# Attention and routed experts on one core: the output projection and the gate logits moved into the attention, two blocks projected in front of it instead of three

## The chip, the cores and the metric

The kernel runs on one core of a Trainium2 chip. Its time is that of one execution on the device in microseconds (us). Engines are PE (matrix products), ACT (ScalarE), DVE (VectorE), POOL (GpSimd) and SP (which here only issues DMAs). Each runs its own list of instructions in order; semaphores order the engines against each other.

## The reference, cut to what matters

x has 2 batches of 2048 tokens of 256 numbers, 4096 tokens in all.

```
h = layernorm(x)
q, k, v, g = h Wq.T, h Wk.T, h Wv.T, h Wg.T      # 16 query heads, 4 key heads, of 16
q, k = rotary(rms_norm(q)) * q_gain, rotary(rms_norm(k))
y = (softmax1 - lambda * softmax2)(causal, q k) (v * sigmoid(g))
x = x + y Wo.T                                   # output projection
xf = layernorm(x)
logits = xf gate_w.T                             # 16 experts, top 2 of the 2 best groups
x = x + sum of the 2 chosen experts + shared experts
```

## The kernel before, in words

The tokens are cut into 8 blocks of 512 (4 tiles of 128); blocks 0 to 3 are batch 0. The kernel is a sequence of stages, and each ends before the next begins on an engine: `project`, `attend`, `finish`, `route`, `experts`, combine.

`project` makes q, k, v, g of the first PRE = 3 blocks: LayerNorm, transposes of x on PE, products of 128x448 per tile (q, k, v, g side by side), RMS norm, rotary turn (half of it on POOL), transposes back. The result is split in two rounded parts ("parts"), which SP writes to DRAM, block after block; with block 0 there, SP issues the loads of the rows for the first two attention steps (`load_rows`, 16 DMAs a step).

`attend` has 32 steps, one for each batch, query block J = 0 to 3 and key head k. A step has 5, 13, 21 or 29 units for J = 0, 1, 2, 3; there are 544. In unit t, PE makes the scores of unit t (L827), ACT takes two exponentials of 128x1024 (L594), DVE cuts the causal squares where the unit lies on the diagonal (`cut`, L636, 5 units of each step), and PE makes the values of unit t-2 (L852). PSUM has 8 banks: three pairs for scores (`S_BUFS`), one for the sum of values, one spare. At a step's end DVE copies the sum out (L642), PE turns it in the spare bank (`turn`, L863), and DVE normalises it into Y (L650 to L664).

Blocks 3 to 7 are projected inside `attend`, by a table that names the step in which each begins. Their LayerNorm and norms are DVE's; PE's products stand at fixed units, two consecutive units of every three holding one whole 128x448 product of a tile (L883), behind the scores and the values of that unit; all use the spare bank, in one order (`place`). POOL writes their parts to DRAM.

```
FIRST_STEPS = {PRE + x: n for x, n in enumerate((8, 10, 12, 14, 24))}
at_unit |= {("qkvg", i, t): first[n] + 11 + 3 * t for t in range(BT)}
```

`finish` does the rest of the attention block for all 8 blocks in a loop: x is loaded again, Y turned (L1090), output projection (L1098), residual sum (L1048), LayerNorm with ACT's square root, the normalised x turned (L1107, kept in XT for the shared experts) and written to DRAM (`xn_rows`, by POOL), gate logits (L1116). The load of all expert weights W, 6930 KB, is SP's last DMA in `attend`, and `finish`'s own constants are issued behind it on the same queue.

`route` (mostly DVE) chooses experts and slots from the logits; `experts` and the combine follow. The kernel has a second branch of `attend` for large gains (`bounded` is false), which doesn't run with this data.

Of the kernel before, what the change touches and what calls it, by code (L numbers as in the profile page):

```python
# [28 lines left out]
P = 128  # L29
# [21 lines left out]
PRE = 3  # L51
# [51 lines left out]

def project(nc, w, W, X, V, psum, q_parts, k_parts, rows, rows_in, consts, const_src, consts_in, bounded, flag_rdy):

    with ExitStack() as ctx:
# [33 lines left out]
        outq = own("p_outq", [P, PARTS, 2, BLK], F32R)  # L140
        outk = own("p_outk", [KV, PARTS, BLK], F32R)
# [4 lines left out]
        x_in = [sem(f"p_x_in{i}") for i in range(PRE)]  # L146
# [4 lines left out]
        tr_rdy, hi_rdy, lo_rdy, parts_out = sem("p_tr_rdy"), sem("p_hi_rdy"), sem("p_lo_rdy"), sem("p_parts_out")  # L151
# [17 lines left out]

        block = ctx.enter_context(nc.Block())  # L170

        @block.sync
        def _(sp):
            for i in range(PRE):
                sp.dma_start(X[:, i * BT:(i + 1) * BT, :], x_dram[:, i * BT:(i + 1) * BT, :]).then_inc(x_in[i], 16)
# [17 lines left out]
            sp.wait_ge(parts_out, 16 + PRE * OUT_DMAS * 16)  # L193

        @block.gpsimd
        def _(pool):
# [3 lines left out]
            for h in range(2):  # L200
                at = V_AT[h] + 2 * HALF + h
                nc.gpsimd.memset(v5[:, :, at:at + 1], 1.0).then_inc(v_set, 1)
            pool.wait_ge(const_in, 16 * CONSTS)
# [10 lines left out]
        def _(act):  # L214
# [6 lines left out]
            for dst, src in zip(consts, const_src):  # L221
                act.dma_start(dst[:], src).then_inc(consts_in, 16)
# [41 lines left out]
            step(0, first=True)  # L264
            step(PRE - 2, left=1)
# [4 lines left out]
        def _(dve):  # L270
# [92 lines left out]
            step(0, first=True)  # L363
            step(PRE - 2, left=1)
            step(PRE - 1, left=0)
            take_low(PRE - 1)

        @block.tensor
        def _(pe):
# [40 lines left out]
            for i in range(1, PRE - 1):  # L410
                step(i)
            step(PRE - 1, last=True)
            transpose_f(PRE - 1)


def attend(nc, w, W, V, Y, psum, q_parts, k_parts, rows, rows_in, consts, const_in, bounded_flag, flag_rdy, weights_in):

    with ExitStack() as ctx:
# [6 lines left out]
        general = carve(W[:].rearrange("p e n -> p (e n)"))  # L425
# [27 lines left out]
        FIRST_STEPS = {PRE + x: n for x, n in enumerate((8, 10, 12, 14, 24))}  # L453
        at_unit = {("turn", n): last[n] + TURN for n in range(len(STEPS))}
        for i, n in FIRST_STEPS.items():
            at_unit |= {("x", i, c): first[n] + 6 + 2 * c for c in range(DC)}
            at_unit |= {("qkvg", i, t): first[n] + 11 + 3 * t for t in range(BT)}
            at_unit |= {("f", i, g): first[n + 1] + 11 + 2 * g for g in range(3)}
        uses = sorted(at_unit, key=lambda use: at_unit[use])
        place = {use: x for x, use in enumerate(uses)}  # L460
        late = sorted(FIRST_STEPS)

        chunks_upto = [2 * sum(len(chunks_of(J)) for _, J, _ in STEPS[:n]) for n in range(len(STEPS) + 1)]

        cap, ident, lam, identb, mask = consts
        probs = sb("a_probs", [P, P_BUFS, 2, BLK])
# [6 lines left out]
        chunkmax = general([P, MAXES, BPB])  # L473
        negmax = general([P, MAXES])
        maxpart = general([P, PARTS, MAXES], F32R)
        maxT = general([MAXES, PARTS, P], F32R)

        p_x, p_xn = general([P, BT, DIM]), general([P, BT, DIM])
        p_xnT = general([P, DC, BLK])
        p_stats, p_mv = general([P, BT, 6]), general([P, BT, 2])  # L480
        p_var, p_rstd, p_half = general([P, BT]), general([P, BT]), general([P, BT * NORMED])
        p_raw = general([P, BT, COLS])
        p_ra = general([P, BT, QK])
        p_ss, p_rr = general([P, BT * NORMED]), general([P, BT * NORMED])
        p_qn, p_rb, p_f = (general([P, BT, QK]) for _ in range(3))
        p_sg = general([P, BT, KV])
        p_wt = general([P, DC, COLS])
        p_rot = general([P, TILES, 2 * HD])
        p_gain = general([P, HEADS])
        p_outq = sb("a_outq", [P, PARTS, 2, BLK], F32R)  # L490
        p_outk = sb("a_outk", [KV, PARTS, BLK], F32R)
        b_const_in, b_x_in, spare_rdy, spare_used = (sem("b_" + n) for n in ("const_in", "x_in", "spare_rdy", "spare_used"))
        b_step, b_raw, b_exp, b_qn, b_rb, b_v = (sem("b_" + n) for n in ("step", "raw", "exp", "qn", "rb", "v"))
        b_lo, b_out = sem("b_lo"), sem("b_out")
        B_CONSTS, OUT_DMAS = 4, 2 * len(Q_SLOTS) + len(K_SLOTS)
        RSQRT_STEPS = 2 + 3 * 3
        XN_STEP = 1 + 2 + RSQRT_STEPS + 1
        F_STEP = XN_STEP + 1 + 2 + RSQRT_STEPS + 1 + 1 + 1
        B_STEPS = F_STEP + 2 + 3

# [3 lines left out]
        cut_rdy, ot_rdy = sem("a_cut_rdy"), sem("a_ot_rdy")  # L504
        norm_step = sem("a_norm_step")
        ROWS_IN = 2 * (REP + REP) * 16

        maxt = psum[0:MAXES, 0, 0:PARTS * P].rearrange("m (a q) -> m a q", a=PARTS)
        V4 = V[:].rearrange("p (t k c) -> p t k c", k=KV_HEADS, c=VC2)

        def is_bounded(eng):

            eng.wait_ge(flag_rdy, 1)
            return eng.value_load(bounded_flag[0:1, 0:1], min_val=0, max_val=1)
# [4 lines left out]
        def _(sp):  # L519
            rot_src = w["rot"].rearrange("(t p) n -> p t n", p=P)  # L520
            for dst, src in ((p_wt, w["w_qkvg"].rearrange("(c p) n -> p c n", p=P)),
                             (p_gain, w["q_gain"].partition_broadcast(P)),
                             (p_rot[:, 0:TILES // 2, :], rot_src), (p_rot[:, TILES // 2:TILES, :], rot_src)):
                sp.dma_start(dst, src).then_inc(b_const_in, 16)
            x_dram = w["x"].rearrange("b (t p) d -> p (b t) d", p=P)
            for n in range(2, len(STEPS)):
                b, J, k = STEPS[n]
                sp.wait_ge(s_rdy, PAIRS * first[n - 1])
                if b * BPB + J in late:
                    sp.wait_ge(b_out, (late.index(b * BPB + J) + 1) * OUT_DMAS * 16)  # L530
                load_rows(sp, rows, q_parts, k_parts, n, rows_in)
                for i in late:
                    if FIRST_STEPS[i] == n:
                        if i > PRE:
                            sp.wait_ge(spare_rdy, place["x", i - 1, 0] + 1)
                        sp.dma_start(p_x, x_dram[:, i * BT:(i + 1) * BT, :]).then_inc(b_x_in, 16)
            sp.wait_ge(b_out, len(late) * OUT_DMAS * 16)
            sp.wait_ge(s_rdy, PAIRS * UNITS)
            sp.dma_start(W[:], w["experts"].rearrange("e p n -> p e n")).then_inc(weights_in, 16)

        @block.gpsimd
        def _(pool):
            pool.wait_ge(b_const_in, 16 * B_CONSTS)
            for x, i in enumerate(late):
                pool.wait_ge(b_qn, x + 1)
                heads = "p t (h d) -> p t h d"
                qn, rb = p_qn.rearrange(heads, d=HD), p_rb.rearrange(heads, d=HD)
# [5 lines left out]
                done.then_inc(b_rb, 1)  # L553
                b, tok = i // BPB, slice(i % BPB * BLK, (i % BPB + 1) * BLK)
                for c in range(2):
                    pool.wait_ge(b_lo, x * 3 + c + 1)
                    for slot, part in enumerate(Q_SLOTS):
                        nc.gpsimd.dma_start(q_parts[b, c * 16:(c + 1) * 16, slot, :, tok],
                                            p_outq[:, part, c, :].bitcast(F32)).then_inc(b_out, 16)
                pool.wait_ge(b_lo, x * 3 + 3)  # L560
                for slot, part in enumerate(K_SLOTS):
                    nc.gpsimd.dma_start(k_parts[b, :, slot, :, tok], p_outk[:, part].bitcast(F32)).then_inc(b_out, 16)

        @block.scalar
        def _(act):
            within = is_bounded(act)

            def bring_maxima(n, h):

                act.wait_ge(mt_rdy, n * 2 + h + 1)  # L570
                nc.scalar.copy(maxT, maxt).then_inc(mt_sb, 1)
# [6 lines left out]
            def all_units(bounded):  # L578
                for t, (n, pieces) in enumerate(units):
# [3 lines left out]
                    for x, i in enumerate(late):  # L583
                        if t == first[FIRST_STEPS[i] + 1] + 2:
                            act.wait_ge(b_raw, (x + 1) * BT)
                            nc.scalar.activation(p_sg, p_raw[:, :, QK + KV:COLS], ACT.Exp,
                                                 scale=-1.0).then_inc(b_exp, 1)
# [9 lines left out]
            with act.If(within < 1):  # L597
                all_units(bounded=False)
# [4 lines left out]
        def _(dve):  # L603
# [3 lines left out]
            within = is_bounded(dve)  # L607
            NORM_STEPS, MAX_STEPS = 4, 2

            def find_maxima(n, h):  # L610
# [9 lines left out]
                nc.vector.tensor_reduce(negmax, chunkmax[:, :, 0:J + 1], AX.X, ALU.max,  # L620
                                        negate=True).then_inc(max_step, 1)
                dve.wait_ge(max_step, (n * 2 + h) * MAX_STEPS + 1)
                nc.vector.tensor_copy(maxpart[:, 0, :], negmax).then_inc(max_step, 1)
                dve.wait_ge(max_step, (n * 2 + h) * MAX_STEPS + 2)
                nc.vector.tensor_tensor(maxpart[:, 1, :], negmax, maxpart[:, 0, :].bitcast(F32),
                                        ALU.subtract).then_inc(mp_rdy, 1)

            def cut(t):

                n, pieces = units[t]  # L630
                for g in range(PAIRS):
                    u = t * PAIRS + g
                    dve.wait_ge(exp_rdy, u + 1)
                    for h, i, lo, at in pieces:
                        square = probs[:, u % P_BUFS, :, at:at + P]
# [8 lines left out]
            def normalise(n):  # L644

                b, J, k = STEPS[n]
                at = n * NORM_STEPS
# [3 lines left out]
                dve.wait_ge(norm_step, at + 1)  # L651
# [4 lines left out]
                dve.wait_ge(norm_step, at + 2)  # L656
# [4 lines left out]
                y = Y[:, b * KV_HEADS + k, J * BT:(J + 1) * BT, :, :].rearrange("p t h c -> p (t h) c")  # L661
                nc.vector.tensor_tensor(y[:, :, 0:HALF], normed[:, :, 0, :], normed[:, :, 1, :],
# [1135 lines left out]
```

## Time and profile before

| | us |
|---|---|
| median of 3 runs (1539.54 to 1540.91) | 1539.78 |
| profiled execution: its time | 1543.3 |
| profiled execution: span, granted clock 0.941 on the mean | 1541.6 |
| first exponential | 110.76 |
| last exponential ends | 1141.9 |
| last logits, end of `finish` | 1237.0 |
| `route` ends, first expert | 1301 |
| combine begins | 1444 |

The span is that of the instructions; the time of the execution has a little around it. Starts are counted from the span's start.

### The profile page before, as it was taken

How to read it: one execution, taken by the hardware profiler on the slowest of the kernel's cores; microseconds unless marked ns; L12 is line 12 of the kernel's file. 1: busy time of each engine (PE TensorE's matmuls, PEld its weight loads, DVE VectorE, ACT ScalarE, POOL GpSimd, SP SyncE). 2: the span in 40 equal slices, each digit the busy share in tenths (PEclk: the TensorE clock that was granted, in tenths of full speed). 3: DMA queues.
4: the chain of work that ended last, by engine and by line, in shares of the span. 5: the costliest groups of instructions: out<-in, count | busy, mean ns of one | idle time of the engine just before them, and what ended most of it. 6: DMA issues, size and time to landing. Idle time of an engine off the chain costs nothing. (4 is left out here: it accounts for less than half of the span.)

```text
span 1541.6 us, 27183 instructions
## 1 busy us (share of the span) xinstructions
PE 1244.9 (81%) x9887; PEld 543.5 (35%) x9888; DVE 677.2 (44%) x1740; ACT 1198.3 (78%) x1431; POOL 219.1 (14%) x236
## 2 busy tenths in 40 slices
PE   3518888899898898888898888888857828999897
PEld 2203222222222222232222222222216727888554
DVE  3617334554616316454336222110214587666366
ACT  2329999998999999999999999999964401888310
POOL 2100000110202002000002000000000001555475
PEclk9759999999999999999999999999988855999999
DMA  2354142243504402232314233311045210555544
GB/s 74 114 172 126 54 103 63 69 124 82 138 1 115 105 1 84 73 106 83 87 38 121 58 69 69 69 31 39 1 152 183 76 66 21 154 160 153 107 144 139
DMA packets 80893, 139.72 MB, mean 91 GB/s; under 512 B 24976, under 2 KB 49296, under 8 KB 78608
## 3 DMA queue, kind: packets, MB, share of 16 engines
q1 hardware_dynamic: 62512, 100.79, 24.1%
q0 software_dynamic: 12864, 36.19, 8.7%
q10 hardware_dynamic: 5408, 1.26, 0.4%
q8 instruction: 71, 1.16, 0.3%
q14 instruction: 38, 0.31, 0.1%
HBM read 98.34 MB, written 39.85 MB: 90 GB/s over the span
## 5 line engine op out<-in xcount | busy, mean ns | idle before, releaser
L594 ACT ACTIVATE a_probs<-psum 128x1024 f32<-128x1024 f32 x1088 | 1006.2, 1096 | 24.4 <-PE psum L827 23.5
L852 PE MATMUL psum<-a_probs,V 128*32 128x512 f32 (+3 forms) x5120 | 581.9, 540 | 7.2 <-DVE a_outT L642 2.6
L827 PE MATMUL psum<-q_rows,k_rows 32*128 32x512 f32 (+3 forms) x2560 | 276.5, 447 | 150.8 <-ACT a_probs L594 132.9
L636 DVE TENSOR_TENSOR a_probs<-a_probs,a_cap 128x256 f32<-128x256 f32 x512 | 200.4, 429 | 450.1 <-ACT a_probs L594 448.0
L827 PEld LDWEIGHTS psum<-q_rows,k_rows 32*128 32x128 f32 x2560 | 116.4, 183 | 546.8 <-ACT a_probs L594 468.1
L852 PEld LDWEIGHTS psum<-a_probs,V 128*32 128x32 f32 x5120 | 111.6, 108 | 163.0 <-issue 120.5
L1424 ACT COPY work<-W 128x770 f32 x80 | 66.7, 834 | 81.0 <-DVEq L1452 62.4
L549 POOL TENSOR_TENSOR W<-W 128x640 f32<-128x640 f32 x10 | 22.1, 2234 | 675.5 <-DVE W L730 675.5
L1414 POOL DMA_INDIRECT work<-xn_rows,token x80 | 75.7, 946 | 118.6 <-POOLq L1147 64.5
L1507 PE MATMUL psum<-e_xsT,work 128*128 128x128 f32 x640 | 89.0, 283 | 0.5 <-issue 0.3
L1507 PEld LDWEIGHTS psum<-e_xsT,work 128*128 128x128 f32 x640 | 79.3, 195 | 5.7 <-issue 3.2
L1586 ACT ACTIVATE c_act<-psum,W 128x512 f32<-128x512 f32 x16 | 11.0, 687 | 76.8 <-PE psum L1640 76.8
L1640 PE MATMUL psum<-XT,W 128*128 (+1 forms) x128 | 60.2, 616 | 3.3 <-DVEq L1595 3.3
L981 POOL DMA_DIRECT2D xn_rows<-f_xn x8 | 6.1, 762 | 379.1 <-DVE f_xn L1068 379.1
L1472 DVE TENSOR_TENSOR work<-psum,work 128x256 f32<-128x256 f32 x80 | 34.0, 425 | 49.4 <-PE psum L1516 49.4
L1516 PE MATMUL psum<-work,e_hid 128*128 128x256 f32 x160 | 49.6, 392 | 0.8 <-DVE e_hid L1465 0.8
L883 PE MATMUL psum<-W 128*128 128x448 f32 x80 | 40.8, 591 | 4.5 <-DVE W L710 2.4
L642 DVE COPY a_outT<-psum 128x512 f32<-128x512 f32 x32 | 22.1, 691 | 46.0 <-PE psum L852 46.0
L1495 PE MATMUL psum<-e_ident,work 128*128 128x128 f32 x160 | 31.5, 279 | 8.0 <-DMA work<-xn_rows,token 8.0
L714 DVE COPY W<-psum 128x448 f32<-128x448 f32 x20 | 12.4, 622 | 54.9 <-PE psum L883 54.9
L1098 PE MATMUL psum<-f_wo,f_yT 128*128 128x256 f32 x128 | 34.7, 432 | 2.2 <-ACT f_yT L997 2.2
L1458 DVE COPY e_xsT<-psum 128x256 f32<-128x256 f32 x80 | 33.2, 415 | 5.8 <-PE psum L1495 5.7
(178 smaller groups left out, 1070.4 us busy)
## 6 DMA issues: line engine op xcount, KB each, us to landing
q_rows<-q_parts SPq DMA_DIRECT2D x256, 64.0 KB, 2.7
k_rows<-k_parts SPq DMA_DIRECT2D x64, 256.0 KB, 5.3
k_rows<-k_parts SPq DMA_DIRECT2D x64, 192.0 KB, 3.8
q_parts<-a_outq POOLq DMA_DIRECT2D x40, 256.0 KB, 4.1
sorted_y<-work SPq DMA_DIRECT2D x80, 128.0 KB
k_rows<-k_parts SPq DMA_DIRECT2D x64, 128.0 KB, 2.5
W<-experts SPq DMA_DIRECT2D x1, 6930.0 KB, 20.1
q_parts<-p_outq SPq DMA_DIRECT2D x24, 256.0 KB
```

The source lines that it names most:

```text
L594: nc.scalar.activation(probs[:, u % P_BUFS], psum[:, s * 2:s * 2 + 2, :], ACT.Exp, scale=SCALE).then_inc(exp_rdy, 1)
L636: done = nc.vector.tensor_tensor(square, square, cap[:, None, :].to_broadcast([P, 2, P]), ALU.min)
L827: done = nc.tensor.matmul(out[:, at:at + BLK - lo], k_rows[TILE_ROWS[head], i * P:(i + 1) * P], q_rows[TILE_ROWS[head], lo:BLK], start=(at ...
L852: done = nc.tensor.matmul(psum[head * VC:(head + 1) * VC, ACC, lo:BLK], V4[:, b * QT + i, k, V_AT[h]:V_AT[h] + VC], probs[:, u % P_BUFS, h ...
L883: done = nc.tensor.matmul(psum[:, SPARE, 0:COLS], p_xnT[:, c, t * P:(t + 1) * P], p_wt[:, c, :], start=(c == 0), stop=(c == DC - 1))
L1098: last = nc.tensor.matmul(proj[:, t, :], yT[:, c, t * P:(t + 1) * P], wo[:, c, :], start=(c == 0), stop=(c == DC - 1))
L1414: nc.gpsimd.indirect_dma_start(xs[:, t % RING, :], None, xn_rows, bass.IndirectOffsetOnAxis(ap=token[:, t:t + 1], axis=0)).then_inc(x_in[t ...
L1424: nc.scalar.copy(wt[:, r, 0:EW], W[:, bass.ds(e, 1), :])
L1472: nc.vector.tensor_tensor(ys[:, r, :], psum[:, 4 + s, 0:DIM], wt[:, r, EW:EW + DIM], ALU.add).then_inc(ys_rdy, 1)
L1507: last = nc.tensor.matmul(psum[:, 2 + s, m * ET:(m + 1) * ET], wt[:, r, a:a + INTER], xsT[:, s, c, :], start=(m == 0 and c == 0), stop=(c ...
L1516: nc.tensor.matmul(psum[:, 4 + s, 0:DIM], hid[:, s, :], wt[:, r, AT_W2:AT_W2 + DIM], start=True, stop=True).then_inc(y_rdy, 1)
L1640: last = nc.tensor.matmul(psum[:, 2 + 2 * s + m, :], W[:, EXPERTS + s, a:a + INTER], XT[:, c, bass.ds(j * BLK, BLK)], start=(c == 0), stop ...
```

## The change: a plan of pieces in the attention

Two blocks are projected in front (PRE = 2), six inside the attention, and behind each block's four steps its output projection, residual sum, second LayerNorm and gate logits stand inside the attention too. The function `finish` goes away. A function `plan()` gives every bank use of a projection or output its units: one small TensorE piece per unit, then in the unit behind the last one DVE's copy out of the bank ("take"), and a unit is used by one piece or take only. The order of projections and outputs is a list:

```diff
-PRE = 3
+PRE = 2
+BESIDE = [("projection", 2), ("output", 0), ("projection", 3), ("projection", 4), ("output", 1), ("projection", 5),
+          ("output", 2), ("projection", 6), ("output", 3), ("projection", 7), ("output", 4), ("output", 5),
+          ("output", 6), ("output", 7)]
...
+            def bank(use, t, pieces):
+                while any(x in taken for x in range(t, t + pieces + 1)):
+                    t += 1
+                taken.update(range(t, t + pieces + 1))
+                for x in range(pieces):
+                    at[use + (x,)] = t + x
+                at[use + ("take",)] = t + pieces
...
+            def projection(i, t):
+                at["moments", i], at["root", i], at["xn", i] = t, t + 1, t + 3
+                t += 4
+                for c in range(DC):
+                    t = bank(("xT", i, c), t, 1)
+                for tile in range(BT):
+                    t = bank(("qkvg", i, tile), t + (tile == 0), 4)
+                at["sigmoid", i], at["squares", i], at["sums", i], at["rms", i] = t, t, t + 1, t + 2
+                at["qn", i], at["turned", i], at["v", i], at["f", i] = t + 3, t + 4, t + 5, t + 7
+                t += 8
+                for g in range(F_GROUPS):
+                    t = bank(("fT", i, g), t, 1)
+            def output(j, t):
+                for c in range(DC):
+                    t = bank(("yT", j, c), t, 1)
+                for h in range(HALVES):
+                    t = bank(("wo", j, h), t + (h == 0), 4)
+                at["moments2", j], at["root2", j], at["xn2", j] = t, t + 1, t + 3
+                t += 4
+                for c in range(DC):
+                    t = bank(("x2T", j, c), t, 1)
+                return bank(("gate", j), t + 1, BT)
```

Pieces are: four 128x128 transposes (xT, fT, yT, x2T), half a tile's product of 128x224 (qkvg), one 128x256 product of the output projection (wo), or a tile's gate products. Inside the 544 units lie 238 of them; block 7's output, units 549 to 578, has no attention beside it. By hand through the plan, 20 takes with a piece one unit behind them fall into diagonal units.

Further parts: all 8 blocks of x are loaded once, at the start, and stay in X; Y becomes two blocks `y`; the five constants of the attention are issued by POOL, no longer by ACT; the flag `bounded` is read inside `project`; SP doesn't wait for the last parts at `project`'s end; roots of the second LayerNorm are DVE's steps; `xn_rows` goes out from inside the attention. `route` loads it back, PE turns it (L1309) and ACT copies it into XT; the load of W moves from the attention's end behind these loads.

```diff
-            for dst, src in zip(consts, const_src):
-                act.dma_start(dst[:], src).then_inc(consts_in, 16)
...
-            sp.wait_ge(parts_out, 16 + PRE * OUT_DMAS * 16)
...
+            sp.dma_start(ident[:], w["ident"]).then_inc(ident_in, 16)
+            for i in range(XN_BUFS):
+                sp.dma_start(xn[:, i], kept[i]).then_inc(xn_in[i], 16)
             for dst, src in ((bias[:], w["gate_b"].partition_broadcast(P)),
...
+            sp.dma_start(W[:], w["experts"].rearrange("e p n -> p e n")).then_inc(weights_in, 16)
```

On PE, where a tile of a late block is projected, before (L827 scores, L852 values, L883 the tile's product):

```order
L827 MATMUL psum<-q_rows,k_rows 128x512 x4
L852 MATMUL psum<-a_probs,V 32x512 x4
L883 MATMUL psum<-W 128x448
L827 MATMUL psum<-q_rows,k_rows 128x512 x4
L852 MATMUL psum<-a_probs,V 32x384 x4
L852 MATMUL psum<-a_probs,V 32x128 x4
L883 MATMUL psum<-W 128x448
L827 MATMUL psum<-q_rows,k_rows 128x512 x4
L852 MATMUL psum<-a_probs,V 32x512 x4
```

And such a tile on PE now (L941 scores, L966 values, L1000 the pieces):

```order
L966 MATMUL psum<-a_probs,V 32x512 x4
L1000 MATMUL psum<-W 128x224
L941 MATMUL psum<-q_rows,k_rows 128x512 x4
L966 MATMUL psum<-a_probs,V 32x512 x4
L1000 MATMUL psum<-W 128x224
L941 MATMUL psum<-q_rows,k_rows 128x512 x4
L966 MATMUL psum<-a_probs,V 32x384 x4
L966 MATMUL psum<-a_probs,V 32x128 x4
L1000 MATMUL psum<-W 128x224
L941 MATMUL psum<-q_rows,k_rows 128x512 x4
L966 MATMUL psum<-a_probs,V 32x512 x4
L1000 MATMUL psum<-W 128x224
```

Two products in consecutive units have become four halves in four.

On DVE, in the second half of projection 6, now (L707 cuts, L806 q and k normed, L713 copy-out of a step, L811 the turn, L853 residual sum of output 3, L816 to L820 the gate of v, L721 to L736 the step's normalisation, L827 q and k finished, L837 and L838 roundings):

```order
L806 TENSOR_TENSOR W<-W 128x1280
L713 COPY a_outT<-psum 128x512
L811 TENSOR_TENSOR W<-W 128x1280
L853 TENSOR_TENSOR X<-X,psum 128x512
L816 TENSOR_SCALAR W<-W 128x256
L817 RECIPROCAL W<-W 128x256
L820 TENSOR_TENSOR V<-W 128x8x8 x4
L721 RECIPROCAL a_inv<-psum 128x32
L724 TENSOR_TENSOR a_inv<-a_inv,a_lam 128x16
```

and its cuts right behind:

```order
L707 TENSOR_TENSOR a_probs<-a_probs,a_cap 128x2x128 x2
L827 TENSOR_TENSOR W<-W 128x4x320
L707 TENSOR_TENSOR a_probs<-a_probs,a_cap 128x2x128 x4
L837 CAST p_outq<-psum 128x512
L838 TENSOR_TENSOR p_outq<-psum,p_outq 128x512
L837 CAST p_outq<-psum 128x512
```

Before, the same work of a late block stood in a step without an output's sum (L719 to L744 the same operations, L752 and L753 roundings, L759 v):

```order
L728 TENSOR_TENSOR W<-W 128x4x16
L730 TENSOR_TENSOR W<-W 128x1280
L735 TENSOR_TENSOR W<-W 128x1280
L636 TENSOR_TENSOR a_probs<-a_probs,a_cap 128x2x128 x6
L740 TENSOR_TENSOR W<-W 128x1280
L743 TENSOR_SCALAR W<-W 128x256
L744 RECIPROCAL W<-W 128x256
```

A step's copy-out, a residual sum and the gate of v now stand between two of the large operations and the cuts.

On SP, at the start of `route`, before the list began with the row of r_bias; now it begins so:

```order
L1162 DMA r_ident<-ident 128x128
L1164 DMA work<-xn_rows 128x4x256 x4
L1168 DMA r_bias<-gate_b 128x16
L1168 DMA r_before<-before 128x16
L1168 DMA r_order<-order 128x16
L1175 DMA r_upper<-upper 128x128
```

The three constants of the choice (L1168) stand behind the identity and four loads of 512 KB.

## Rows read from the trace of the kernel before

**Rows 1.** Windows by stage: busy time of each engine, granted clock, DMA share.

```profile
330.00:1140.00 810.00, 694.33 (x6156) 201.28 (x6152) 284.99 (x718) 791.82 (x862) 43.69 (x56) 1.00 0.27 67
...
1237.00:1301.00 64.00, 33.95 (x191) 31.43 (x192) 59.69 (x186) 1.91 (x2) 0.20 (x1) 0.55 0.10 39
```

**Rows 2.** Costliest groups: busy us, mean ns, idle before and its releaser.

```profile
L594 ACT ACTIVATE a_probs<-psum 128x1024 f32<-128x1024 f32 x1088 | 1006.2, 1096 | 24.4 <-PE psum L827 23.5
...
L636 DVE TENSOR_TENSOR a_probs<-a_probs,a_cap 128x256 f32<-128x256 f32 x512 | 200.4, 429 | 450.1 <-ACT a_probs L594 448.0
...
L719 DVE TENSOR_TENSOR W<-W 128x1280 f32<-128x1280 f32 x5 | 7.4, 1480 | 0.0
```

**Rows 3.** ACT's group from 266 to 815; timeline of ACT, idle before in brackets.

```profile
L594 ACT ACTIVATE a_probs<-psum 128x1024 f32<-128x1024 f32 x567 | 526.8, 1076 | 22.4 <-PE psum L827 22.2
...
349.87 1.94 ACT L594 ACTIVATE a_probs<-psum 128x1024 f32<-128x1024 f32 x2 [1.17 <-PE psum L827]
...
356.31 1.94 ACT L594 ACTIVATE a_probs<-psum 128x1024 f32<-128x1024 f32 x2 [0.29 <-PE psum L827]
```

**Rows 4.** Timeline of PE and DVE inside the attention.

```profile
338.60 0.51 PE L827 MATMUL psum<-q_rows,k_rows 32*128 32x512 f32 x4 [0.42 <-ACT a_probs L594]
...
340.03 0.66 PE L876 MATMUL psum<-a_ident,W 128*128 128x128 f32 x4
...
340.62 0.50 PE L827 MATMUL psum<-q_rows,k_rows 32*128 32x512 f32 x4
...
347.57 0.68 DVE L710 COPY W<-psum 128x512 f32<-128x512 f32 x1
...
348.31 1.02 PE L883 MATMUL psum<-W 128*128 128x448 f32 x2 [0.82 <-DVE W L710]
...
349.26 0.51 PE L827 MATMUL psum<-q_rows,k_rows 32*128 32x512 f32 x4
```

**Rows 5.** Timeline of the start, on ACT's and SP's queues.

```profile
9.04 2.02 ACTq L222 DMA_DIRECT2D a_cap<-cap  x1
...
13.03 1.28 ACT L227 ACT_TABLE_LOAD   x1 [12.88 <-issue]
...
84.02 2.74 SPq L188 DMA_DIRECT2D k_parts<-p_outk  x4
...
103.86 0.41 SPq L524 DMA_DIRECT2D W<-w_qkvg  x1
...
110.76 1.94 ACT L594 ACTIVATE a_probs<-psum 128x1024 f32<-128x1024 f32 x2
```

**Rows 6.** Timeline of the attention's end and the finish.

```profile
1146.65 0.28 DVE L664 TENSOR_TENSOR Y<-a_normed 128x128 f32<-128x128 f32 x1
...
1161.59 1.94 PE L1090 MATMUL psum<-f_ident,f_y 128*128 128x128 f32 x8 [16.24 <-DMA f_gw<-gate_w]
...
1236.78 0.22 DVE L1035 COPY logits<-psum 128x64 f32<-128x64 f32 x1 [6.76 <-PE psum L1116]
```

**Rows 7.** Timeline, prices: root steps, moments, transposes' and gate's products.

```profile
331.50 1.40 DVE L694 BATCH_NORM_STATS2 W<-W 128x6 f32<-128x256 f32 x4
...
335.53 0.16 DVE L685 SCALAR_TENSOR_TENSOR W<-W 128x4 f32<-128x4 f32 x1
...
1171.87 3.72 PE L1098 MATMUL psum<-f_wo,f_yT 128*128 128x256 f32 x16 [1.10 <-ACT f_yT L997]
...
1233.15 3.60 PE L1116 MATMUL psum<-f_gw,f_xT 128*128 128x16 f32 x16 [1.10 <-ACT f_xT L1006]
```

**Rows 8.** Timeline of the route, and DMA issues from 1140 to 1301.

```profile
1241.36 0.69 DVE L1259 TENSOR_TENSOR Y<-Y,r_bias 128x512 f32<-128x512 f32 x1
...
1258.61 1.00 PE L1348 MATMUL psum<-r_chosen,r_ones 128*128 128x16 bf16 x32 [21.86 <-DVEq L1297]
...
W<-experts SPq DMA_DIRECT2D x1, 6930.0 KB, 20.1
...
Y<-b SPq DMA_DIRECT2D x1, 2048.0 KB, 9.6
```

More of the change, by code:

```diff
@@ L263, in _ @@
             root(1)
-            step(0, first=True)
-            step(PRE - 2, left=1)
+            step(0, first=True, left=1)
+            within["act"] = is_bounded(act)
             step(PRE - 1, left=0)
@@ L459, in attend, with plan @@
-        uses = sorted(at_unit, key=lambda use: at_unit[use])
-        place = {use: x for x, use in enumerate(uses)}
-        late = sorted(FIRST_STEPS)
-        chunks_upto = [2 * sum(len(chunks_of(J)) for _, J, _ in STEPS[:n]) for n in range(len(STEPS) + 1)]
+        chunks_upto = [2 * sum(len(chunks_of(J)) for _, J, _ in STEPS[:n]) for n in range(len(STEPS) + 1)]
+        late = list(range(PRE, BLOCKS))
+        COLS2, HALVES, F_GROUPS = COLS // 2, BT // 2, 3
+        def plan():
+            at, taken, order = {}, set(), {}
+            for n, t in enumerate(last):
+                at["turn", n] = t + TURN
+                order["turn", n] = t + TURN
+                taken |= {t + TURN, t + TURN + 1}
+            def bank(use, t, pieces):
[5 more added lines that the diff above has]
+                at[use + ("take",)] = t + pieces
+                order[use] = t
+                return t + pieces + 1
+            def projection(i, t):
[10 more added lines that the diff above has]
+                    t = bank(("fT", i, g), t, 1)
+                return t
+            def output(j, t):
[8 more added lines that the diff above has]
+                return bank(("gate", j), t + 1, BT)
+            ends = {"projection": 0, "output": 0}
+            for kind, i in BESIDE:
+                if kind == "projection":
+                    ends[kind] = projection(i, ends[kind])
+                    assert ends[kind] <= first[i * KV_HEADS - 1] + 3
+                else:
+                    ends[kind] = output(i, max(ends[kind], last[(i + 1) * KV_HEADS - 1] + TURN + 2))
+                    assert i + 2 >= BLOCKS or at["yT", i, DC - 1, "take"] <= last[(i + 2) * KV_HEADS] + TURN
+            order = sorted(order, key=lambda use: order[use])
+            return at, {use: x for x, use in enumerate(order)}, max(ends.values())
@@ L483, in attend @@
[L483 to L492, printed above, removed]
```

713 lines of the change are left out of this document (328 added, 385 removed).

## The prediction

> **What bounds the kernel now.** I read the windows by stage first. In the long stretch of the attention ACT, which takes the exponentials, is busy for 791.82 of 810 us, while PE has 694.33 and DVE 284.99 [rows 1]. The costliest groups say that ACT's 1088 exponentials cost 1006.2 us and that ACT idled only 24.4 us before them, 23.5 of it on PE's score products [rows 2]. A unit is two of them, so 2 × 0.925 = 1.85 us, and 544 units are 1006 us that the change leaves as they are. The attention gains what of the 24.4 goes away, and loses whatever makes ACT wait anew. The rest of the gain must come from what stands before the first exponential (110.76 us of it [rows 5]) and behind the last head (1146.93 to 1237.0 [rows 6]), where PE, DVE and ACT take turns and no engine is full.
>
> **Start.** Block 0's and block 1's parts go out, SP issues 32 row loads, and then block 1's parts until 84.02 + 2.74 = 86.76. Block 2 follows through the same buffer and holds the stage's end until 103.8 [rows 5]. With two blocks in front, the last thing in SP's queue is block 1's issue, and SP no longer waits for it to land. ACT also loses five DMA issues between 9.04 and 13.03, ahead of the table load that block 0's first square root waits for. POOL's queue takes them beside its memsets, which nothing waits for until the attention. I take 2.9 us of the 4 (X's five further loads share the DMA engines). So SP ends at 86.8 − 2.9 = 83.9. From the old barrier to the first exponential it was 110.76 − 103.86 = 6.9; with 0.7 for the barrier and 0.9 less for the flag, now read inside the projection, the first exponential comes at 83.9 + 0.7 + 6.0 = 90.6. **−20.2 us** (bounds: −16, if X's 4 MB delay the weights by the whole 4 us; −24, if the whole 4 us are won and the rows are issued sooner).
>
> **Attention, what it wins.** The 24.4 us of idle are mostly gaps of 0.29 to 1.17 us, one at each of 40 128x448 products: 22.2 us on score products between 266 and 815, of which 2.5 lie elsewhere, so 19.7 [rows 3]. PE needs 1.43 us for a unit's scores and values (338.60 to 340.03), so 0.42 is free under the 1.85. A 128x448 product adds 0.95 us (348.31 to 349.26) [rows 4] and overruns by 0.53; where ACT waited 0.29 for it, three score buffers had carried about 0.25 over. Half a product, taken as half the time, adds 0.48 and overruns by 0.06. Four transposes add 0.59 (340.03 to 340.62), overrun by 0.17, and no gap follows them in ACT's rows [rows 3, 4]. Of four half pieces in a row the overrun is 0.24, as much as is carried. I take 0.1 us lost for each of 38 groups of four (24 projected tiles, 14 halves of the output projection), −19.7 + 3.8 = **−15.9 us**. Ends: nothing lost (−19.7), and 0.35 for each group, if half a product takes 0.6 like the transposes (−6).
>
> **Attention, what it loses.** A copy out of the spare bank stands in DVE's queue behind the causal cuts of a diagonal unit. At 347.57 such a copy started right behind two cuts, the product that needed it came at 348.31, and ACT waited 1.17 us at 349.87 where it waited 0.29 at 356.31 [rows 3, 4]. The plan puts 20 such copies, with a piece one unit behind them, into diagonal units. At 0.65 us each (the 0.88 that the row has over its neighbour, less what half a piece leaves free) this is **+13 us**. Ends: 0.2 (+4) and 0.88 (+18).
>
> Then DVE's own load. Each step has 16 cuts at 0.43 = 6.4 us [rows 2], a copy-out of 0.7 and a normalisation of 1.5, 8.6 us together, and a step of block 0 has only 5 units, 9.3 us. What the plan adds to DVE is 17 us for the second half of a projection (five operations over 1280 columns at 1.48 [rows 2], six roundings at the 0.68 of a bank's copy [rows 4], roots of 2.35 as below, and 3 for the sigmoid's reciprocal and small ones) and 10 for an output (six copies or sums of a bank, and 5.6 for the LayerNorm as below). Most of it falls into steps of 21 or 29 units, 39 to 54 us, and fits. It doesn't in the first step of projection 2, nor where the second halves of projections 6 and 7 stand in steps of 13 units beside a copy-out and a residual sum, as the order shows. There a cut or a copy-out comes 3 to 6 us late, PE's values wait, and ACT runs dry when the six probability buffers are full. I count 3.5 + 6 + 4.5 + 4 (outputs 2 to 5) = **+18 us**. Ends: 4 (probability buffers cover it) and 40 (below). The attention thus moves by −15.9 + 13 + 18 = +15.1.
>
> **Tail.** Before, 1237.0 − 1146.9 = 90.1 us lie (1236.78 + 0.22 to 1146.65 + 0.28) between the last normalised head and the route [rows 6], 16.24 of them PE's wait, until 1161.59, for 16 KB that stood behind the 6930 KB of expert weights in SP's queue. Now only block 7's output stands there, one chain through one bank. Two transposes with copy-out cost 2 × (0.66 + 0.68 + 0.15) = 3.0 [rows 4]. Two halves of the output projection, with four products each, cost 2 × (1.9 + 0.69 + 0.15) = 5.5 (a half of the 3.72 us that a block's products took at 1171.87 [rows 7]). The LayerNorm costs 4.19 from the moments at 331.50 to the last root step's end at 335.69 (of which the roots are 2.35), 1.40 again for the normalised x, and hops: 6.0 [rows 7]. Two more transposes are 3.0, the gate 1.8 (half of 3.60) + 0.22. That is 19.7 us. The gate's products took those 3.60 us at the half clock, behind a PE that had idled 1.10 us just before [rows 7] and whose clock was 0.55 in the route behind [rows 1]. I add 2.6 for gate and transposes: 22.3 and 90.1 − 22.3 = **−67.8 us** (−70 all warm, −62 with every product at the half clock and twice the hops). The Trainium skill's "TensorE: Matmul & The Clock Gate", Part 1, says that a PE left idle falls to 1.2 GHz and returns to 2.4 under sustained work; by that the whole chain could be at the lower rate, which is the −62.
>
> **Route.** PE now turns x again, 64 transposes with ACT's copies, read back from DRAM. They are done well before the counts that started 21.6 us behind the last logits (1258.61 − 1237.0 [rows 8]). But SP issues the choice constants, which DVE needed at 1241.36, 4.4 us in, behind the identity and four loads of 512 KB. b's load of 2048 KB, as many bytes, took 9.6 us from issue to landing [rows 8], so the constants land 6 us (at the 345 GB/s of W's load) to 11 us in, not by 4.4: **+4 us** (+1 to +7; −1 if the constants overtake and the granted clock, 0.55 here before [rows 1], rises). The Trainium skill, "DMA: Bandwidth & Descriptors", section on queues, rings and completion order, has SP's descriptors consumed in ring order on each engine, which puts the constants' last bytes behind the whole 2 MB; by it the wait would be 6 us and the sum 2 us more. W's load of 20.1 us moves from the attention's end to the route's queue and lands some 40 us into its 64, hidden. Experts and combine keep their instructions.
>
> **Sum.** −20.2 + 15.1 − 67.8 + 4 = −68.9. The profiled execution has a span of 1541.6 and a time of 1543.3; it lies 3.5 above the median of 1539.78, so I subtract the same from the median: 1470.9, or **1471 us**.
>
> **Rivals.**
> *ACT never waits (1440).* The carry of 0.25 us holds every half piece and the buffers hold DVE's lateness, so attention moves by −16, as the transposes without a gap suggest [rows 3, 4]. Against it stands the copy at 347.57. Time: 1471 − 31 = 1440 (13 + 18 of DVE's lateness gone).
> *DVE becomes the bound (1510).* In all six projections the second half, and in seven outputs the LayerNorm, delay cuts as in the worst places: 6 × 6 + 7 × 3 = 57 in place of 18: 1471 + 39 = 1510. For it: DVE obeys one queue and the plan sets its work without regard to the cuts. Against: in the long stretch it is busy 35% (284.99 of 810) [rows 1].
> *Slower (1555).* The price sits in the piece, not in its columns: each of 238 pieces costs ACT what a full product did, 0.37 us (between the 0.29 at 356.31 and the mean of 19.7/40 = 0.49) [rows 3]. That is 88 us where 3.8 were taken, 1471 + 84 = 1555, and the change is lost from (3.8 + 69)/238 = 0.31 us a piece on. Against it are the transposes, whose units are pieces too and show no gap [rows 4].
> *Rows come late (1497).* One spare bank serves all pieces in one order. If an output set between two projections holds the next one back by its own 14 units, the rows of that block come 14 × 1.85 = 26 us after its step could start, and the stages in front and behind give that much back. Against it: the plan leaves 12 units (22 us) between projection 2's last copy and its first step, and 20 and more for the others.
>
> **Chances.** Forecast 0.56 (its own range 1456 to 1486), ACT never waits 0.13, DVE bound 0.20, late rows 0.06, slower 0.03, an unforeseen small change 0.02. I leave out the slower cases, the late rows and the ends of the first two rivals: 1446 to 1502. A measurement of this kernel tells 0.2%, some 3 us, from no change. Faster 0.95, same 0.01, slower 0.04.
>
> **What would show it.** The first exponential at 90 to 92; ACT's idle before its exponentials at 35 to 45 us, in gaps that begin behind copies in diagonal units and behind cuts, and none in quiet units with one half piece; 20 to 24 us from the last normalised head to the first reduction of the route; a wait of DVE for the bias constants of about 4 us; W landed before the experts. It is wrong if ACT's idle before exponentials is under 15 us, or over 65, or if PE waits for rows at a step's start.

## The result, and the profile after

The changed kernel takes 1524.2 us (median of 4, 1520.39 to 1524.88) against 1540.35 of the kernel before: a ratio of 0.988, 95% interval 0.987 to 0.990. That is faster by 16 us; the forecast was 69. The profiled execution has a span of 1523.1 and took 1524.88. Cut at the first exponential, the last, the last logits and the end of the route, the two profiles differ so:

| us | before | now | moved | forecast |
|---|---|---|---|---|
| to the first exponential | 110.8 | 88.7 | −22.0 | −20.2 |
| first to last exponential | 1031.1 | 1091.8 | +60.7 | +15.1 |
| to the last logits | 95.1 | 31.0 | −64.1 | −67.8 |
| route | 63.7 | 71.5 | +7.8 | +4 |
| experts and combine | 240.9 | 240.0 | −0.9 | 0 |

The front and the tail came nearly as forecast; 46 of the 50 us that are missing are in the attention. The page's group of the exponentials, which answers to [rows 2]:

```profile
L666 ACT ACTIVATE a_probs<-psum 128x1024 f32<-128x1024 f32 x1088 | 1021.0, 1047 | 69.7 <-PE psum L941 58.6
```

ACT idled 69.7 us before them where it had idled 24.4, and its busy time rose by 15 (1006.2 to 1021.0): a unit's two exponentials take 1.94 us behind a gap and 1.85 in a long row, where each overlaps the one before it. So a gap costs ACT more than its idle time. Most gaps are small: of 189 in the trace, 143 are under 0.2 us, 10.9 us together. The timeline of PE where a tile is projected (L941 scores, L966 values, L1000 a half product) answers to [rows 4]:

```profile
164.41 1.06 PE L966 MATMUL psum<-a_probs,V 128*32 128x512 f32 x8
165.41 0.65 PE L1000 MATMUL psum<-W 128*128 128x224 f32 x2
165.99 0.51 PE L941 MATMUL psum<-q_rows,k_rows 32*128 32x512 f32 x4
166.43 1.06 PE L966 MATMUL psum<-a_probs,V 128*32 128x512 f32 x8
167.42 0.65 PE L1000 MATMUL psum<-W 128*128 128x224 f32 x2
```

From a half product to the next scores it is 0.58 us, not 0.48, and a unit with one is 2.01 us (165.41 to 167.42) where ACT needs 1.85. Whole products had 0.95. The timeline of all engines in the second half of projection 2, beside output 0 (L707 cuts, L806 and L811 q and k, L847 copy of y's transpose, L983 transposes, L966 values):

```profile
193.38 1.43 DVE L707 TENSOR_TENSOR a_probs<-a_probs,a_cap 128x256 f32<-128x256 f32 x4
...
194.96 1.07 PE L966 MATMUL psum<-a_probs,V 128*32 128x384 f32 x16 [1.57 <-DVE a_probs L707]
194.98 1.49 DVE L806 TENSOR_TENSOR W<-W 128x1280 f32<-128x1280 f32 x1
...
196.51 1.49 DVE L811 TENSOR_TENSOR W<-W 128x1280 f32<-128x1280 f32 x1
...
198.03 0.69 DVE L847 COPY W<-psum 128x512 f32<-128x512 f32 x1
...
198.87 1.08 PE L983 MATMUL psum<-a_ident,W 128*128 128x128 f32 x4 [2.84 <-DVE W L847]
199.57 1.75 DVE L817 RECIPROCAL W<-W 128x256 f32<-128x256 f32 x1
...
199.88 0.80 PE L941 MATMUL psum<-q_rows,k_rows 32*128 32x512 f32 x4
...
200.61 1.94 PE L966 MATMUL psum<-a_probs,V 128*32 128x512 f32 x8
200.78 1.94 ACT L666 ACTIVATE a_probs<-psum 128x1024 f32<-128x1024 f32 x2 [5.20 <-PE psum L941]
```

Read it from the bottom. ACT idled 5.20 us for scores. PE had them in its list behind two transposes for output 0, and the second waited 2.84 us for DVE to copy the first out of the spare bank. DVE had that copy behind two operations of 1.49 us, which belong to projection 2 and which PE didn't wait for. Before that PE had waited 1.57 us for the cuts. Behind the waits PE's own instructions are slow: 1.94 for values that take 1.06. The windows give the granted clock of two such stretches and of the tail:

```profile
180.00:213.00 33.00, 25.81 (x230) 9.02 (x230) 25.87 (x55) 25.42 (x29) 5.77 (x5) 0.90 0.16 48
...
872.00:923.00 51.00, 40.75 (x334) 12.89 (x332) 28.49 (x70) 40.58 (x44) 9.42 (x15) 0.90 0.42 107
...
1181.00:1212.00 31.00, 16.71 (x68) 12.01 (x68) 12.00 (x39) 0.00 (x0) 0.75 (x1) 0.65 0.05 17
```

The first two have 0.90, where the long stretch of [rows 1] had 1.00; the tail has 0.65. At the start (ACT, SP, ACT), answering to [rows 5]:

```profile
9.50 1.28 ACT L235 ACT_TABLE_LOAD   x1 [9.35 <-issue]
...
79.70 3.04 SPq L197 DMA_DIRECT2D k_parts<-p_outk  x4
...
88.73 3.85 ACT L666 ACTIVATE a_probs<-psum 128x1024 f32<-128x1024 f32 x4
```

The table load begins 3.5 us earlier, and block 1's parts end at 82.7. The tail (L736 normalisation, L1027 output projection, L1041 gate, L874 logits), answering to [rows 6] and [rows 7]:

```profile
1185.33 0.28 DVE L736 TENSOR_TENSOR W<-a_normed 128x128 f32<-128x128 f32 x1
...
1189.13 3.78 PE L1027 MATMUL psum<-W 128*128 128x256 f32 x8 [0.78 <-DVE W L847]
...
1207.71 3.60 PE L1041 MATMUL psum<-o_gw,W 128*128 128x16 f32 x16 [0.78 <-DVE W L871]
1211.34 0.22 DVE L874 COPY logits<-psum 128x64 f32<-128x64 f32 x1 [3.69 <-PE psum L1041]
```

From the normalised head to the logits it is 26.0 us (1185.61 to 1211.56). Each half of the output projection took 3.7 us and not 1.9: it too ran at the half clock. And the route, DVE and PE, answering to [rows 8]:

```profile
1214.58 0.69 DVE L1210 TENSOR_REDUCE r_mx<-logits 128x32 f32<-128x512 f32 x1 [3.01 <-PEq L428]
1224.76 0.69 DVE L1217 TENSOR_TENSOR flat<-flat,r_bias 128x512 f32<-128x512 f32 x1 [6.27 <-DMA r_order<-order]
1236.62 6.06 PE L1309 MATMUL psum<-r_ident,work 128*128 128x128 f32 x32 [11.15 <-DMA work<-xn_rows]
1242.52 0.95 PE L1316 MATMUL psum<-r_chosen,r_ones 128*128 128x16 bf16 x32
```

DVE waited 6.27 us for the choice constants.

### The profile page after: what moved, and what is told of

It reads as the page before. It is cut to its first block and busy times, and to the rows that moved or that the text cites. A ratio compares the mean times of both kernels' runs of the same rounds, so it can differ in the third digit from the quotient of the medians.

```text
span 1523.1 us, 27358 instructions
## 1 busy us (share of the span) xinstructions
PE 1283.7 (84%) x10047; PEld 565.1 (37%) x10048; DVE 721.9 (47%) x1892; ACT 1173.7 (77%) x1391; POOL 228.1 (15%) x253
## 3 DMA queue, kind: packets, MB, share of 16 engines
q1 hardware_dynamic: 61072, 98.17, 23.2%
q10 hardware_dynamic: 4688, 1.06, 0.3%
## 5 line engine op out<-in xcount | busy, mean ns | idle before, releaser
L666 ACT ACTIVATE a_probs<-psum 128x1024 f32<-128x1024 f32 x1088 | 1021.0, 1047 | 69.7 <-PE psum L941 58.6
L966 PE MATMUL psum<-a_probs,V 128*32 128x512 f32 (+3 forms) x5120 | 592.3, 549 | 21.0 <-DVE a_outT L713 8.7
L941 PE MATMUL psum<-q_rows,k_rows 32*128 32x512 f32 (+3 forms) x2560 | 280.2, 452 | 89.3 <-ACT a_probs L666 62.7
L707 DVE TENSOR_TENSOR a_probs<-a_probs,a_cap 128x256 f32<-128x256 f32 x512 | 198.2, 428 | 329.3 <-ACT a_probs L666 325.5
L941 PEld LDWEIGHTS psum<-q_rows,k_rows 32*128 32x128 f32 x2560 | 117.2, 185 | 373.8 <-ACT a_probs L666 278.5
L966 PEld LDWEIGHTS psum<-a_probs,V 128*32 128x32 f32 x5120 | 113.0, 109 | 179.8 <-issue 128.4
L983 PE MATMUL psum<-a_ident,W 128*128 128x128 f32 (+1 forms) x248 | 42.9, 298 | 37.3 <-DVE W L865 12.3
L1000 PE MATMUL psum<-W 128*128 128x224 f32 x192 | 62.0, 405 | 1.8 <-DVE W L790 1.5
L635 POOL DMA_DIRECT2D xn_rows<-W x8 | 6.3, 791 | 381.2 <-DVE W L865 381.2
L983 PEld LDWEIGHTS psum<-a_ident,W 128*128 128x128 f32 (+1 forms) x248 | 27.5, 145 | 82.3 <-issue 54.4
L1000 PEld LDWEIGHTS psum<-W 128*128 128x128 f32 x192 | 28.6, 188 | 76.2 <-issue 71.6
L1027 PE MATMUL psum<-W 128*128 128x256 f32 x128 | 46.6, 458 | 3.5 <-DVE p_outk L838 1.2
```

What stands on the lines that cost most here:

```text
L666: nc.scalar.activation(probs[:, u % P_BUFS], psum[:, s * 2:s * 2 + 2, :], ACT.Exp, scale=SCALE).then_inc(exp_rdy, 1)
L707: done = nc.vector.tensor_tensor(square, square, cap[:, None, :].to_broadcast([P, 2, P]), ALU.min)
L941: done = nc.tensor.matmul(out[:, at_:at_ + BLK - lo], k_rows[TILE_ROWS[head], i * P:(i + 1) * P], q_rows[TILE_ROWS[head], lo:BLK], start=( ...
L966: done = nc.tensor.matmul(psum[head * VC:(head + 1) * VC, ACC, lo:BLK], V4[:, b * QT + i, k, V_AT[h]:V_AT[h] + VC], probs[:, u % P_BUFS, h ...
L983: done = nc.tensor.transpose(psum[0:src.shape[2], SPARE, k * P:(k + 1) * P], src[:, k, :], ident[:])
L1000: done = nc.tensor.matmul(psum[:, SPARE, h * COLS2:(h + 1) * COLS2], p_xnT[:, c, k * P:(k + 1) * P], p_wt[:, c, h * COLS2:(h + 1) * COLS2] ...
```

## The experiments

Theories. **1:** a copy behind a diagonal unit's cuts holds PE's next piece. **2:** DVE's long operations are late, and PE's pieces, values and scores stand behind them in one list. **3:** a piece costs ACT what it overruns. In the results, "attention" is the time from the first to the last exponential in one execution, 1091.8 us in the changed kernel; choice_first and route2, which have the same attention, gave 1091.8 and 1091.7.

**Copies ahead of the cuts** (takes_first).

```diff
+                    for x, i in enumerate(late):
+                        project_takes(x, i, t)
+                    for j in range(BLOCKS):
+                        output_takes(j, t)
                     if t in diagonal:
                         cut(t)
```

> DVE's copies out of the spare bank stand ahead of the causal cuts of their unit, all else as in the changed kernel (first exponential 88.7, last 1180.6, so 1091.8 us of attention). Theory 1, a copy behind a cut holds PE's next piece: attention shorter by 10 to 13 us, time 1511 to 1514. Theory 2, DVE's long operations are what is late: under 4 us, time 1520 to 1525. Theory 3, each piece overruns its unit by 0.16 us on PE: no change.

Measured: 1503.98 us, ratio to before 0.976 (0.975 to 0.978); attention 1072.9, 18.9 shorter where theory 1 had 10 to 13. But the edit tests more than theory 1: it also puts the copies ahead of the long operations of their own unit. The copy of 198.03 above, in a unit without cuts, now stands ahead of one of the two operations (DVE, ACT):

```profile
196.17 0.68 DVE L850 COPY W<-psum 128x512 f32<-128x512 f32 x1
...
196.77 2.51 DVE L827 TENSOR_TENSOR W<-W 128x1280 f32<-128x1280 f32 x1
...
198.16 5.61 ACT L666 ACTIVATE a_probs<-psum 128x1024 f32<-128x1024 f32 x6 [2.80 <-PE psum L951]
```

The gap of 5.20 is 2.80 there, though the copy passed no cut. So the order of the copies is worth 18.9 us; how much of it is theory 1's cuts was not tried apart.

**Short DVE operations** (dve_light); the kernel leaves out three quarters of these operations' work.

```diff
-  then(nc.vector.tensor_tensor(p_ra, raw, raw, ALU.mult))
+  then(nc.vector.tensor_tensor(p_ra[:, 0:1, :], raw[:, 0:1, :], raw[:, 0:1, :], ALU.mult))
   ... and so the sums, norm, turn, gate and sum; bn_stats on 64 of 256 columns
```

> The long DVE operations of a late projection (squares, sums, norm, turn, sum, gate) work on one tile of four, and the moments read a quarter of the columns; copies, pieces and cuts stay. Theory 2, late DVE operations hold PE: attention shorter by 35 to 46 us (the steps with a wait of over 3 us fall to 1 to 2 over their exponentials). Theory 3, the pieces cost it: at most 8 us shorter. Theory 1: at most 8 too.

Measured: one run of 1499.4; attention 1068.6, 23.2 shorter. The gap of 5.20 became this (timeline of PE and ACT):

```profile
193.57 1.07 PE L966 MATMUL psum<-a_probs,V 128*32 128x384 f32 x16 [0.94 <-DVE a_probs L707]
...
195.44 1.00 PE L983 MATMUL psum<-a_ident,W 128*128 128x128 f32 x4 [0.79 <-DVE W L847]
...
197.26 1.94 ACT L666 ACTIVATE a_probs<-psum 128x1024 f32<-128x1024 f32 x2 [2.44 <-PE psum L941]
```

Theory 2 holds, but by less than its 35 to 46 us. In what stays of that gap, PE waits 0.94 us for the cuts and 0.79 for the copy, and runs slowly behind them (1.00 us for transposes that take 0.66 in [rows 4]).

**Narrow products** (pe_light); three quarters of the product columns are left out, and DVE copies repeated columns.

```diff
-  psum[:, SPARE, h * COLS2:(h + 1) * COLS2], ..., p_wt[:, c, h * COLS2:(h + 1) * COLS2]
+  psum[:, SPARE, h * COLS2:h * COLS2 + COLS2 // 4], ..., p_wt[:, c, h * COLS2:h * COLS2 + COLS2 // 4]
```

> The products of the projections and of the output projection compute a quarter of their columns (56 of 224, 64 of 256), as many pieces in the same units; transposes and gate stay, and DVE copies as many numbers. Theory 3, a piece costs its overrun of 0.16 us: attention shorter by 18 to 25 us (152 pieces). Theory 2: under 8 us shorter. If a piece has a fixed part of 0.2 us besides its columns, the pitch from a piece to the next scores goes from 0.58 to about 0.30.

Measured: one run of 1500.5; attention 1072.3, 19.5 shorter. The timeline of PE:

```profile
165.00 0.43 PE L1005 MATMUL psum<-W 128*128 128x56 f32 x2
165.39 0.50 PE L946 MATMUL psum<-q_rows,k_rows 32*128 32x512 f32 x4
```

Theory 3 holds with 0.13 us a piece. A quarter of the columns still takes 0.39 us to the next scores: 0.95, 0.58 and 0.39 for 448, 224 and 56 columns; 0.30 was expected. From 224 to 56 columns it falls by only 0.19 us; by that slope, an estimate, the last 56 columns cost 0.06 of the 0.39.

**Choice constants first** (choice_first).

```diff
+            [bias, before, order: three DMAs]
             for i in range(XN_BUFS):
                 sp.dma_start(xn[:, i], kept[i]).then_inc(xn_in[i], 16)
-            [bias, before, order: three DMAs]
```

> In the route, SP issues the three choice constants ahead of the four loads of 512 KB, all else as in the changed kernel. If those loads hold the constants in SP's queue: DVE's wait of 6.27 us for them goes to 1 us or less, the route is 5 to 6 us shorter, time 1518 to 1519. Rival: the loads and transposes end later and the counts wait for them: under 2 us.

Measured: 1521.22 (1520.49 to 1524.0), within the spread of the changed kernel; the route is 72.4 us. The rival held, as DVE's and PE's timelines show:

```profile
1218.71 0.69 DVE L1217 TENSOR_TENSOR flat<-flat,r_bias 128x512 f32<-128x512 f32 x1 [0.68 <-DMA r_order<-order]
...
1244.51 0.17 DVE L1263 COPY r_count<-psum 128x16 f32<-128x16 f32 x1 [5.74 <-PE psum L1316]
...
1237.26 6.32 PE L1309 MATMUL psum<-r_ident,work 128*128 128x128 f32 x32 [10.63 <-DMA work<-xn_rows]
```

The wait of 6.27 went to 0.68 and came back as 5.74, for counts that PE had behind its second 32 transposes, and those waited for loads that SP had issued behind b's 2048 KB.

**An account of DVE's time in the plan** (plan_half): `plan()` adds up DVE's load by unit (cuts, copy-out, normalisation, then each operation it places) and gives an operation or copy the first unit in which the load fits, with an allowance of lateness for each block that is set by hand; the order of blocks is a little different.

```diff
-                at["sigmoid", i], at["squares", i], at["sums", i], at["rms", i] = t, t, t + 1, t + 2
+                for name, cost in (("squares", 1.5), ("sums", 1.75), ("rms", 2.75), ("qn", 1.75), ...):
+                    at[name, i] = task(t, cost, slack)
+                    t = at[name, i] + 1
```

> Copies ahead of the cuts as in the first experiment (attention 1072.9 us there), and the plan keeps an account of DVE's time by unit: a long operation or a copy goes into the first unit where DVE has room for it. Pieces are the same 238 halves. Theory 2, what is left is DVE's late operations that hold PE: attention 1030 to 1045 us, time 1462 to 1476. Theory 3, the pieces themselves: at most 10 us shorter than 1072.9.

Measured: 1473.78 us, ratio 0.956 (0.954 to 0.958); attention 1043.0, 29.9 shorter than with the copies alone. The group of the exponentials:

```profile
L712 ACT ACTIVATE a_probs<-psum 128x1024 f32<-128x1024 f32 x1088 | 1018.3, 1046 | 23.7 <-PE psum L997 12.8
```

The small gaps are as before, 139 under 0.2 us with 10.9 us together. What went are the longer ones: 58.8 us in the changed kernel, 41.6 in takes_first, 12.8 here.

**The account alone** (plan_late), with the cuts first again.

> DVE's account alone, with the copies behind the cuts again as in the changed kernel. If the account and the order of copies are separate causes, attention loses the 30 us that the account brought beside the copies' 19: 1062 us. If the account already keeps copies out of diagonal units without room, the order brings little on top: 1043 to 1050.

Measured: one run of 1488.28; attention 1053.6. Between the two expectations: the account alone is worth 38.2, the order of copies alone 18.9, both 48.8, so they share 8 us.

**Account and narrow products** (light_plan), which leaves out the same columns as pe_light.

> DVE's account with copies first, and the products of both kinds computing a quarter of their columns (56 of 224, 64 of 256). If what is left of the attention above 1006 us of exponentials is the overrun of pieces: 1043 goes to 1020 to 1026 (152 pieces at 0.13). If DVE or rows still hold PE: over 1035.

Measured: one run of 1448.21; attention 1019.4, 23.6 shorter: 0.155 us for each of 152 pieces, where a unit with a half product overran by 0.16. The group of the exponentials:

```profile
L712 ACT ACTIVATE a_probs<-psum 128x1024 f32<-128x1024 f32 x1088 | 1005.9, 1091 | 12.9 <-PE psum L1002 11.8
```

About half of the gain is ACT's busy time, 12.4 us, and the rest its idle time, 10.8; of the gaps under 0.2 us 33 are left, 1.2 us together.

**Whole products** (plan_whole): with the account, two pieces of 448 columns a tile, a unit apart.

```diff
-                    t = bank(("qkvg", i, tile), t + (tile == 0), 4, slack)
+                    t = bank(("qkvg", i, tile), t + (tile == 0), 2, slack, step=2)
```

> As the kernel with DVE's account, but a tile's product in two pieces of 448 columns with a unit without a piece between them, and at most two pieces in consecutive units. If a piece has a fixed part of 0.2 us, four halves (4 x 0.58) cost PE 0.42 us a tile more than two wholes (2 x 0.95): attention 8 to 14 us shorter than with halves, 1020 to 1035 us. Rival, the half size is what keeps ACT fed: 48 products at the 0.29 us that a whole one cost before, so 10 to 14 us longer than with halves.

Measured: 1470.94 (1468.75 to 1472.57); attention 1039.9, 3.1 shorter than with halves. ACT's timeline shows the price of a whole product again:

```profile
139.79 3.77 ACT L712 ACTIVATE a_probs<-psum 128x1024 f32<-128x1024 f32 x4 [0.29 <-PE psum L997]
143.85 3.77 ACT L712 ACTIVATE a_probs<-psum 128x1024 f32<-128x1024 f32 x4 [0.29 <-PE psum L997]
```

Two units with one are 4.06 us, 0.36 over ACT's 3.70. That is 0.72 a tile, against four times 0.155 = 0.62. Neither expectation came: the sizes cost about the same, and since the plan differs in other places too (the changed kernel's order of blocks, other allowances, at most two pieces in a row), the 3 us can't be put down to them.

**Route's queue** (route2): choice constants first, and the second four loads of x ahead of b.

> The changed kernel with the choice constants first in the route's queue and the second four loads of 512 KB ahead of the 2048 KB of b. If PE's transposes of these four blocks held the counts once the constants came early: the route goes from 71.5 to 64 to 66 us, time 1516 to 1519. Rival, transposes or copies of x bind the route wherever their loads stand: under 2 us.

Measured: 1516.4 (1513.74 to 1520.18); route 67.1 us, 4.4 shorter, where 5.5 to 7.5 were expected; the time lies in its range. The loads did hold the counts, and the rival is out.

**Together, with PE kept busy in the tail** (best).

```diff
+            def busy(count):
+                for _ in range(count):
+                    nc.tensor.transpose(psum[:, 0, 0:P], ident[:], ident[:])
...
                     if t == at["x2T", j, c, 0]:
+                        busy((4 if c else 40) * (j == BLOCKS - 1))
```

> DVE's account with copies first, the route's queue with choice constants first and b last, and in the tail transposes of the identity into a free bank while PE would wait, so that it doesn't idle there. If the half clock behind idle stretches made the tail's output products 3.8 us a half: they go to 1.9, the gate's from 3.6 to 1.9, the tail from 30.8 to 25 us; route 67. Time 1473.8 - 5.5 - 4.4 = 1464. Rival, the idle isn't what sets the clock there: tail as before or longer by the added transposes, 1469 to 1472.

Measured: 1464.68 us (1463.6 to 1465.73), ratio 0.9495 (0.948 to 0.951); tail 24.6, route 68.5, attention 1042.6. A half of the output projection and the windows of the same stretch, here and then without the added transposes (plan_half):

```profile
1139.99 1.99 PE L1091 MATMUL psum<-W 128*128 128x256 f32 x8 [0.35 <-DVE W L896]
...
1131.00:1157.00 26.00, 19.51 (x158) 15.95 (x158) 13.16 (x41) 0.87 (x1) 0.75 (x1) 1.00 0.06 21
```

```profile
1131.00:1163.00 32.00, 17.01 (x80) 11.88 (x72) 12.61 (x40) 0.34 (x1) 0.75 (x1) 0.67 0.05 17
```

The clock is 1.00 and not 0.67, and the tail is 6.2 us shorter: PE's waits of 0.8 to 6.5 us between the chain's products had held it down. Of this, some 2.5 us were lost again, as DVE's timeline shows:

```profile
1161.99 0.69 DVE L1276 TENSOR_REDUCE r_mx<-logits 128x32 f32<-128x512 f32 x1 [5.57 <-PEq L426]
```

The route begins 5.57 us behind the last logits, where it was 3.02 in plan_half and route2. This version beats both kernels.

## Why the prediction was wrong

The direction was right, and start and tail lay within their bounds, the route 0.8 us outside. The time lay outside the range because the attention's loss was sized at 15 us and is 61, more than its three upper ends together (52). Its parts, with the 19.7 us of old gaps gone, each measured on top of the one above it:

| new cost in the attention, us | forecast | measured | by |
|---|---|---|---|
| copies behind cuts, DVE's late operations | 13 + 18 | 48.8 | 1091.8 to 1043.0 |
| products' overrun | 3.8 | 23.6 | 1043.0 to 1019.4 |
| rest | 0 | 8.0 | 1019.4 to 1031.1 − 19.7 |

The rest lies mostly in the first steps: up to 205 us light_plan has 8.2 us of ACT's gaps over 0.2 us, and the first 115 us of the attention before had 1.4. It was not tried apart.

- **"Half a product, taken as half the time, adds 0.48 and overruns by 0.06"** is the step that failed for 20 us. It adds 0.58. The row that was nearest, four transposes at 0.59 [rows 4], was in hand and taken only as an upper end. The overrun is 0.16, nearly three times the 0.06, and even that upper end, 13 us for 38 groups, is short of the 23.6.
- **"Of four half pieces in a row the overrun is 0.24, as much as is carried"** failed with it. light_plan shows 0.155 a piece, so nothing of the carry of 0.25 shows; why not was not tried. Gaps were to be absent from quiet units with one half piece, but the 143 small gaps are there, and narrow products leave only 33 of plan_half's 139.
- **"1006 us that the change leaves as they are"** failed by 15: the exponentials' busy time is 1021.0, since many of them now follow a gap. These us are within the parts of the table.
- **Copies behind cuts and DVE's lateness, 13 + 18,** were right as mechanisms and too small by 18 us together. I counted where DVE has too much to do in a step of 13 units. What also counts is what stands next to what. At 198.03 a copy of 0.69 us stood behind two operations of another block that PE didn't wait for, and PE has scores behind that copy. I also read the plan wrongly: projection 7's second half stands in units 380 to 387, in steps of 21, and projection 2's, which I left out, in units 48 to 55, a step of 13, where the gap of 5.20 is. Steps of 21 and 29 units, which I had said fit, held such places too (872 to 923, step of 21 units; a gap of 3.37 at 451.9, step of 29). Behind them PE ran at the half clock, which no term had.
- **Start:** −22.0 for −20.2. The table load of the first root began 3.5 us earlier, not 2.9; block 1's parts ended at 82.7, not 83.9, and 6.0 us lay behind them, not 6.7.
- **Tail:** −64.1 for −67.8. The 3.7 us are the output projection's halves at 3.7 where 1.9 was taken; the bound of −62 had them at the half clock.
- **Route:** +7.8 for +4. The wait for the constants was the 6 us that the queue's order gives, not 4, and the stage began 3.01 us behind the logits (0.41 before). The Trainium skill's "DMA: Bandwidth & Descriptors", section on queues, rings and completion order, has descriptors consumed in ring order on each engine; the wait agrees with that. But choice_first shows that this wait alone didn't bind the route. The step that failed is "They are done well before the counts": PE's second 32 transposes ended at 1242.68, where the counts began, and they held them as soon as the constants came early.
- **Sums.** 16 cuts at 0.43 are 6.9, not 6.4, and the tail's parts add up to 19.5, not 19.7; neither changes the outcome.
- **Rivals.** "DVE becomes the bound", 1510, had the right cause of the larger part of the loss. "Rows come late" didn't happen: PE's score products waited 0.3 us for rows in the whole attention, and their weight loads 4.6 us, at most 1.2 at a time. "Slower", with its price in the piece, had half a point: a part of a piece's cost doesn't shrink with its columns. ACT's 69.7 us of idle is beyond the 65 that was named as proof against the forecast.

What stays open: why the route began 3 us behind the last logits in the changed kernel and 5.6 in the last one, and how much of the 48.8 us is the half clock behind DVE's waits; neither was tried apart. Not every such wait is followed by it: in takes_first PE waited 1.57 and 1.19 us at the place above, and its values took 1.06 us behind that.

## What to carry to other kernels

Before work of one engine is spread into the gaps of another, price the small piece by a row of its own size, or by the nearest small one, not by a share of the large one. Ask of every operation that the plan puts on a third engine, "who waits behind it in its list, and who behind that one?": a copy of 0.69 us behind 3 us of patient work stood in a gap of 5.2 us of the busiest engine, and putting the copy ahead of half of that work took 2.4 off. Here an account of the third engine's time by unit gave back 38 us with the same pieces, and one exchange in the order, copies ahead of cuts and long operations, 19; both together 49.

## What the runs showed of the hardware

Products of 448, 224 and 56 columns, two rows each in the trace, took 0.95, 0.58 and 0.39 us to the next scores. In the tail, with PE's waits of 0.8 to 6.5 us between products the granted clock was 0.67; with the waits filled by transposes of the identity it was 1.00, and 3.8 us of products became 2.0. The Trainium skill's "TensorE: Matmul & The Clock Gate", Part 1, has the two levels, 1.2 and 2.4 GHz, and activity as what lifts the lower one; these rows agree with both.
